# The one-hot for the edge sums made on GpSimd in two passes, and the sums stored from ScalarE's queue

### Which function is being tuned?

```python
# edges sorted by dst; x (3125, 128), src/dst (50000,), edge_attr_128 (50000, 128)
edge_index = jnp.stack([src, dst])
x = _layernorm(x + _L0_gnn_ref(x, edge_index, ...))   # segment_sum(x[src], dst), twice
x = _layernorm(x + _L1_gnn_ref(x, ..., edge_index))   # attention over neighbours, top 8
x = _layernorm(x + _L2_gnn_ref(x, edge_attr_128, src, dst, ...))
x = _layernorm(x + _L3_gnn_ref(x, ..., src, dst))

# in _L2_gnn_ref
msg_in = jnp.concatenate([h[dst], h[src], e], axis=1)
act_e = msg_in @ Wm.T + bm
a = jax.ops.segment_sum(act_e, dst, num_segments=n_nodes) / denom
```

### What does the change do?

`hot_d` is no longer made by VectorE in one comparison of two tensors. GpSimd subtracts the destinations from the node numbers into a new tile `apart`, waits until that is written, and compares `apart` with zero into `hot_d`. GpSimd therefore walks through the windows and groups as the other engines do. The stores of the sums to `se`, which GpSimd's queue issued, are issued by ScalarE's queue after the copy of each window.

```diff
+        apart = m.sb("apart", [P, GT, WIN])
...
         @block.gpsimd
...
-            with pool.Fori(0, NWIN, 2) as w0:
-                for u in range(2):
-                    w = bounded(nc, pool.snap(w0 + u), NWIN - 1)
-                    pool.wait_ge(emptied, w + 3)
+            pool.wait_ge(consts, 4)
+            n = Held(m, pool, "n", MOST, 1)
+
+            def body(w, u, lo, end):
+                with pool.Fori(lo, end) as g:
+                    now = n.value
+                    pool.wait_ge(summed, now + SRING - 1)
                     waited(pool, past)
-                    pool.dma_start(d["se"][bass.ds(w * WIN, WIN), :], seg[:, u, :]).then_inc(stored[u], 16)
-            for u in range(2):
-                pool.wait_ge(stored[u], 16 * NWIN // 2)
+                    nc.gpsimd.tensor_tensor(apart[:], nodes[:, bass.ds(w * WIN, WIN)].unsqueeze(1).to_broadcast([P, GT, WIN]),
+                                            dsts[:, bass.ds(g, 1), :].rearrange("p a j -> p (a j)").unsqueeze(2).to_broadcast([P, GT, WIN]),
+                                            ALU.subtract).then_inc(away, 1)
+                    pool.wait_ge(away, now)
+                    waited(pool, past)
+                    nc.gpsimd.tensor_scalar(hot_d[:], apart[:], 0.0, None, ALU.is_equal).then_inc(dots, 1)
+                    n.add(1)
+
+            windows(m, pool, d["wins"], body)
...
         @block.vector
...
-                    dve.wait_ge(summed, now + SRING - 1)
-                    nc.vector.tensor_tensor(hot_d[:], nodes[:, bass.ds(w * WIN, WIN)].unsqueeze(1).to_broadcast([P, GT, WIN]),
-                                            dsts[:, at, :].rearrange("p a j -> p (a j)").unsqueeze(2).to_broadcast([P, GT, WIN]),
-                                            ALU.is_equal).then_inc(dots, 1)
                     n.add(1)
...
         @block.scalar
...
                 nc.scalar.copy(seg[:, u, :], seg_ps[u][:, 0:D]).then_inc(emptied, 1)
+                act.wait_ge(emptied, w + 3)
+                waited(act, past_act)
+                act.dma_start(d["se"][bass.ds(w * WIN, WIN), :], seg[:, u, :]).then_inc(stored[u], 16)
...
+            for u in range(2):
+                act.wait_ge(stored[u], 16 * NWIN // 2)
```

More of the change, by code:

```diff
@@ L270, in phase_build @@
         seg_ps = [m.ps(f"seg_ps{i}", [WIN, 512]) for i in range(2)]
-        consts, dots, attrs, past, past_act, past_pe, summed, emptied = (
-            m.sem(n) for n in ("consts", "dots", "attrs", "past", "past_act", "past_pe", "summed", "emptied"))
+        consts, dots, attrs, past, past_act, past_pe, summed, emptied, away = (
+            m.sem(n) for n in ("consts", "dots", "attrs", "past", "past_act", "past_pe", "summed", "emptied", "away"))
         hots, counted, stored = ([m.sem(f"{n}{j}") for j in range(2)] for n in ("hots", "counted", "stored"))
```

### Where does the old version spend its time?

One profiled execution on the slowest core, in us unless ns is written; L12 is line 12 of the kernel. 1 busy time (PEld: TensorE's weight loads), 2 busy tenths in 40 slices (PEclk: granted clock), 3 DMA queues, 4 the chain that ended last, 5 costly groups with the idle time before them and its releaser, 6 DMA issues. The chain is left out here.

```text
span 2703.1 us, 39515 instructions
## 1 busy us (share of the span) xinstructions
PE 2115.5 (78%) x8265; PEld 838.9 (31%) x8266; DVE 1749.5 (65%) x3558; ACT 837.8 (31%) x1578; POOL 840.7 (31%) x944
## 2 busy tenths in 40 slices
PE   4988877746988968778778777778773778998998
PEld 1333333313444641112112111112111334544454
DVE  4877777745895558988988889889881332341112
ACT  0122334431000115555545555555541111221000
POOL 1001111110000004777777777777773000000000
PEclk9999999978998985555555555555556889998999
DMA  1222222213121210111011111111113222221110
GB/s 41 81 78 77 75 75 74 72 41 132 48 78 56 68 46 9 16 20 20 16 20 19 17 19 18 18 20 18 18 20 85 66 67 91 63 69 56 52 35 24
DMA packets 204781, 129.56 MB, mean 48 GB/s; under 512 B 34200, under 2 KB 203898, under 8 KB 204744
## 3 DMA queue, kind: packets, MB, share of 16 engines
q1 hardware_dynamic: 176008, 114.32, 14.3%
q0 software_dynamic: 28736, 14.77, 3.6%
HBM read 95.68 MB, written 33.32 MB: 48 GB/s over the span
## 5 line engine op out<-in xcount | busy, mean ns | idle before, releaser
L1374 POOL DMA_INDIRECT g_parts<-heads,at_rowno x800 | 766.6, 958 | 284.1 <-issue 255.2
L1421 PE MATMUL at_s_ps<-at_none,at_identb 128*128 128x448 bf16 x700 | 375.3, 536 | 229.9 <-ACT g_parts L1460 131.5
L817 PE MATMUL g_agg<-g_AT,g_parts 128*128 (+1 forms) x2625 | 523.2, 360 | 40.6 <-PEq L882 37.4
L1422 PE MATMUL at_s_ps<-at_ajp,at_pick 12*128 12x448 bf16 x700 | 373.9, 534 | 0.0
L817 PEld LDWEIGHTS g_agg<-g_AT,g_parts 128*128 128x128 bf16 x2625 | 258.9, 99 | 296.1 <-PEq L882 39.2
L367 PE MATMUL bd_cnt_ps<-bd_hot_hd,bd_hot_lo 128*128 128x512 bf16 x586 | 226.4, 391 | 97.2 <-DVE bd_hot_hd L342 79.5
L342 DVE TENSOR_SCALAR bd_hot_hd<-bd_codes,bd_shifts,gi_places 128x800 bf16<-128x800 int16 x586 | 282.5, 482 | 0.0
L341 DVE TENSOR_SCALAR bd_hot_lo<-bd_low,gi_lows 128x128 bf16<-128x128 int16 x586 | 147.7, 252 | 143.4 <-issue 105.6
L1460 ACT COPY at_S<-at_s_ps 128x448 f32<-128x448 f32 x350 | 181.5, 532 | 169.8 <-PE at_s_ps L1422 119.1
L1421 PEld LDWEIGHTS at_s_ps<-at_none,at_identb 128*128 128x128 bf16 x700 | 73.8, 105 | 481.1 <-ACT g_parts L1460 231.1
L1460 ACT COPY g_parts<-at_s_ps 128x448 f32<-128x448 f32 x350 | 180.9, 531 | 129.6 <-PE at_s_ps L1422 122.1
(11 more groups left out here) (337 smaller groups left out, 2217.6 us busy)
## 6 DMA issues: line engine op xcount, KB each, us to landing
bd_ring<-in_edge_attr SPq DMA_DIRECT2D x293, 128.0 KB, 2.1
g_parts<-heads,at_rowno POOLq DMA_INDIRECT x800, 2.4
g_parts<-ptab SPq DMA_DIRECT2D x12, 672.0 KB, 5.7
ptab<-g_stage SPq DMA_DIRECT2D x14, 336.0 KB, 2.9
c_inv<-inv SPq DMA_DIRECT2D x14, 224.0 KB, 2.6
c_xT<-xT SPq DMA_DIRECT2D x14, 224.0 KB, 2.6
g_meT<-meT SPq DMA_DIRECT2D x14, 224.0 KB, 2.5
g_ind<-ind SPq DMA_DIRECT2D x14, 224.0 KB, 2.5
```

Source lines behind the costliest of these rows:

```text
L817: ins = nc.tensor.matmul(out, d["parts"][:, k, part, :], d["AT"][:, k, bass.ds(c * CH, CH)], start=(k == 0 and part == 0), stop=(k == KB - ...
L1374: nc.gpsimd.indirect_dma_start(G[:, k, :], None, heads, bass.IndirectOffsetOnAxis(ap=rowno[:, k:k + 1], axis=0)).then_inc(q[f"gath{half}"] ...
L1421: nc.tensor.matmul(s_ps[n % SIDES][:, 0:CH], identb[:], none[:, cols], start=True, stop=False)
L1422: nc.tensor.matmul(s_ps[n % SIDES][:, 0:CH], pick[:, h, :], ajp[:, cols], start=False, stop=True).then_inc(q["smm"], 1)
```

### How fast was the old version?

| | before |
|---|---|
| median of 3 runs | 2706.62 us |
| the profiled execution, its own time | 2705.04 us |
| span of its trace | 2703.1 us |
| TensorE, VectorE, ScalarE, GpSimd busy | 2115.5, 1749.5, 837.8, 840.7 us |
| TensorE matmuls of the phase (L367, L368, L373) | 226.4 + 168.6 + 183.8 us busy |
| VectorE passes of the phase (L341, L342) | 147.7 + 282.5 us busy |
| stores of the sums (L292, GpSimd), 98 | 56.5 us busy |
| copies out of PSUM: table loads of ScalarE (L396), 49 | 62.9 us busy |
| granted TensorE clock from 44 to 575 us | 1.00 |

### What happened to the run time?

Run time went up by 6.5%.

The kernel after takes 2882.93 us (median of 4 runs, 2877.83 to 2885.05), the kernel before 2707.23 us beside it: ratio 1.0646, 95% interval 1.0632 to 1.0659. It is slower by 176 us. The profiled execution took 2877.83 us, its span is 2876.2 us.

The account below looks back on a forecast made before the run. VectorE was taken to pace the build's visits at 1.49 us; the new 1.48 us loop cancels its gain. The middle of all cases, +0.29 us in each of 293 visits, adds 85 us to 2703: 2790 us, range 2685 to 2885.

Parts of the forecast that it names:

- The stores: Stores of the sums, moved from GpSimd's queue to ScalarE's, which has slack: counted as zero.
- The 1.49 us: One visit of 256 edges before the change, paced by VectorE: 301.50 - 300.01 = 1.49 us.
- the length of the loop without interference: Serial GpSimd chain through single-buffered hot_d plus the sums: 1.48 us, no shorter than the old visit.
- the comparison, put at 0.18 us: GpSimd's pass that makes hot_d from the difference, estimated at 0.18 us.
- the hand-over to TensorE: Step from GpSimd's finished comparison to the start of TensorE's sums, estimated at 0.1 us.
- the wake after the sums: Step from the end of the previous sums to GpSimd's subtraction, estimated at 0.15 us.
- The start of the subtraction to that of the comparison: On GpSimd, the subtraction of 0.23 us and the gap of 0.2 us after it, together 0.43 us.
- The 0.20 us between the two passes: Idle gap on GpSimd between the dependent subtraction and comparison, put at 0.2 us.
- the forecast's case with interference: GpSimd and VectorE shut each other out in the build; visit becomes 1.7 to 2.1 us; chance 6 in 10.
- interference as the source of the loss: Mutual exclusion of VectorE's and GpSimd's passes: each GpSimd pass waits 0.1 to 0.3 us.

### Why the prediction had the direction right and the size wrong

**The forecast and the result.** The forecast was 2790 us, 83 us more than before; measured were 2882.93 us, 176 us more. The direction was right, the size was not.

**The cause.** The change made the kernel 176 us slower because it put two dependent GpSimd passes into a loop that nothing overlaps: the one-hot has a single buffer, so the subtraction waited for TensorE's sums of the visit before, the comparison for the subtraction, and the next sums for the comparison. The loop is 2.13 us undisturbed and 2.43 us in the mean of 293 visits, where a visit had taken 1.81 us in the mean (529.7 us / 293). The proof is the kernel with the same passes whose subtraction waits only for the comparison before it: it took 2709.29 us, as much as the kernel before (ratio 1.0006, interval 0.9997 to 1.0016), though its phase is still 11 us longer and the earlier end of the stores makes up for most of that. With the comparison left out and the difference used in its place, the kernel took 2697.52 us.

**Right: what bounds the phase, and that the loop is serial.** The prediction said that VectorE paces a visit with 1.49 us and that the new path runs sums, subtraction, comparison, sums through one buffer. That TensorE waited for VectorE is not in the rows that it pointed at, but in the waits of the kernel before (42 to 575 us; us in total, times, longest):

```profile
PEld bd_cnt_ps L367 <- DVE bd_hot_hd L342: 262.8, 557, 8.2
```

The 1.49 us came from a single pair of rows and is one of the shortest visits: the median from sums to sums is 1.66 us and the mean 1.81 us. The waits after show the serial path: 434 us of the subtraction for the sums, 143 us of the sums for the comparison.

**Wrong: the length of the loop without interference.** The prediction put 1.48 us, no shorter than the old visit, so that by itself the loop would cost nothing. It is 2.13 us. Three terms were too small: the comparison, put at 0.18 us, takes 0.37 us; the hand-over to TensorE, put at 0.10 us, takes 0.29 us; the wake after the sums, put at 0.15 us, takes 0.36 us. The start of the subtraction to that of the comparison was put at 0.43 us and takes 0.49 us. That is 0.65 us a visit more than the sum of the forecast. Against the ordinary visit of before, 1.61 us outside the turns of the loop over windows, the loop of 2.13 us is 0.52 us longer, and these visits grew by 0.70 us. The 0.20 us between the two passes was put rightly. The passes were priced from a memset and a select over 128 columns (204 and 282 ns), as if half the columns took less; the comparison over 64 columns took 368 ns and the subtraction, with two inputs, 292 ns. The wake and the hand-over were guessed, with no row behind them. That the undisturbed 2.13 us lies beside the 2.1 us at the top of the forecast's case with interference is chance: another cause made it.

**Wrong: interference as the source of the loss.** The prediction gave it 0.1 to 0.3 us for each pass and let it carry the whole 85 us. It exists but is small: 103 of 293 comparisons were clearly stretched, which comes to 0.09 us in the mean of all and 24 us in the phase. With VectorE's passes cut to 8 columns no comparison took over 0.41 us, and the kernel still took 2845.87 us. The Trainium skill's page "SBUF — State Buffer", section "Who interferes with whom", says that a VectorE tensor_scalar in a two-port mode and a GpSimd pass exclude each other for the whole instruction. The trace agrees in that a comparison that began at the same 304.83 us as VectorE's `hot_hd` took 0.58 instead of 0.37 us; but the 0.21 us that it lost are less than the 0.48 us of `hot_hd`, so a wait for that whole pass is not seen here. VectorE was busy for 358 of 711 us in the phase after. That this kept the price low is not shown: with the subtraction one visit ahead VectorE was busy for 363 of 541 us, and GpSimd's two passes took as long in all (219.4 against 220.8 us).

**Not foreseen: the clock, and the turns of the loop over windows.** From the undisturbed 2.13 to the mean of 2.43 us three things add up to about 0.3 us. The interference is 0.09 us. The sums have a mean of 0.70 instead of 0.62 us (206.2 - 293 x 0.62 = 25 us), because the granted TensorE clock, 1.00 throughout the phase before, had a mean of 0.84 to 0.99 in the stretches of up to 100 us after, where TensorE was busy for 480 of 710 us instead of 440 of 530 us. Two stretches after:

```profile
109.00:112.00 3.00, 1.78 (x6) 0.61 (x6) 0.55 (x2) 1.06 (x3) 0.66 (x2) 0.50 0.17 49
...
300.00:400.00 100.00, 68.99 (x325) 29.73 (x324) 49.69 (x164) 22.81 (x46) 30.98 (x80) 0.86 0.19 55
```

The number behind the comma is TensorE's busy time, the third from the end the granted clock. The 3 us ran at 0.50, which is 1.2 GHz; the 100 us, with TensorE busy for 69 us, have 0.86, a mean of stretches at 1.2 and at 2.4 GHz. 68 of the 293 sums last over 0.65 us, up to 1.06 us, where 2 did before. And the hand-over is 0.6 to 1.7 us long in 49 visits (0.29 us in most), 128.3 - 293 x 0.29 = 43 us. The loop over pairs of windows turns 49 times, and 48 of these visits stand beside an idle time of TensorE that ended with nothing that the profile shows; that the loading of the window entries is what comes late there was not tested. This third part is no loss by the change: the kernel before had long visits at the same 48 places, with a surplus of 48 x (2.85 - 1.61) = 59 us over the others.

**The stores.** The prediction counted them as zero, which was nearly right. With the stores alone on ScalarE's queue the kernel took 2698.91 us, 8 us less than before: GpSimd's queue had needed 11.1 us from its last store to the next phase, ScalarE's needs 2.4 us. The kernel after has this gain too, and the loop lost 180 us against it.

**The sum, with what was measured.** 180 us more in the loop, 9 us less at the end of the phase, 2 us more behind it: 173 us, the difference of the two spans (2876.2 - 2703.1).

### What carries over to other kernels?

When work moves to an idle engine, draw the loop of waits before adding up busy times: with a single buffer every pass and every hand-over of the new engine lies between two uses by the consumer, and here three hand-overs and two passes of 0.3 to 0.4 us came to 1.5 us. Let every step that needs nothing from the consumer run before the wait for it; moving one wait behind the subtraction took back 174 us. Price small passes and hand-overs from rows of the same engine and kind, and doubt any that has no row.

### What did the runs show of the hardware?

- On GpSimd, with VectorE not in the way, a comparison with a constant over 128x64 f32 takes longer (368 ns) than a subtraction of two tensors of that size (292 ns); dependent passes leave 0.20 us idle between them, and TensorE starts 0.29 us after the end of the comparison.
- With the stores on GpSimd's queue the next phase began 11.1 us after the last of them was issued, with the same stores on ScalarE's queue 2.4 us after it.
- In the kernel with a branch around the four matmuls of the sums on TensorE the next count product started 0.87 us after the start of the sums, without the branch 0.68 us (medians). The branch was not tested alone.
